# A graph layer's gathers: seven tiles of each block beside the sort in three passes, nine in the block loop

**Profiler page.** How to read it: one execution, slowest core, us unless ns; L and a number is a source line. 1 busy time by engine, 2 the same in 40 slices (tenths; PEclk the granted TensorE clock), 3 DMA queues, 4 the chain that set the end, 5 groups by cost and what they waited for, 6 DMA issues and landing times.

```text
span 1676.4 us, 22464 instructions
## 1 busy us (share of the span) xinstructions
PE 1232.8 (74%) x6271; PEld 984.0 (59%) x6271; DVE 1035.1 (62%) x2696; ACT 541.1 (32%) x1992; POOL 898.1 (54%) x895
## 2 busy tenths in 40 slices
PE   3887576766866766887587677776778776778898
PEld 2676465656765766765365445554455454555787
DVE  8778676586675676463566556665665656666322
ACT  2353244343242443301232232332323222333232
POOL 0476756545455455556666566666666666662000
PEclk8799787888888888967888779888788888889999
DMA  7113334634334334444533334533343433432122
GB/s 234 46 65 59 85 108 115 115 96 118 100 106 111 98 106 111 122 86 112 107 101 98 95 99 112 103 103 105 102 110 95 104 102 104 108 97 52 36 75 71
DMA packets 163422, 166.44 MB, mean 99 GB/s; under 512 B 84677, under 2 KB 135897, under 8 KB 163308
## 3 DMA queue, kind: packets, MB, share of 16 engines
q0 software_dynamic: 39712, 108.02, 24.7%
q1 hardware_dynamic: 102428, 37.71, 9.4%
q10 hardware_dynamic: 21168, 19.35, 3.9%
HBM read 136.86 MB, written 28.14 MB: 98 GB/s over the span
## 4 chain that ended last, share of the span: by engine, by line
PE 38%; DVE 18%; another core or an unknown queue 18%; issue 16%; ACT 8%; DMA 1%; ACTq 1%; SPq 0%; POOL 0%; DVEq 0%; POOLq 0%
PE bank L1724 37%; DVE S L1295 3%; ACT big L1507 3%; DVE big L972 1%; ACT big L1666 1%; DVE neg L1333 1%; DVE lg L1321 1%; DVE hm L1316 1%; DVE ag L1306 1%; DVE pos L1344 1%; DVE bst L1351 1%; ACT ovr L1562 1%; ACT xn L1640 1%; ACT S L1647 1%
## 5 line engine op out<-in xcount | busy, mean ns | idle before, releaser
L837 POOL DMA_INDIRECT rows<-gated_rows_dram,ring_i x516 | 511.5, 991 | 295.9 <-issue 151.8
L1724 PE MATMUL bank<-rows,S 128*128 128x257 f32 (+1 forms) x2254 | 577.9, 397 | 61.2 <-issue 32.0
L1724 PEld LDWEIGHTS bank<-rows,S 128*128 128x128 f32 x2254 | 436.4, 200 | 173.4 <-issue 87.7
L744 POOL DMA_INDIRECT rows<-gated_rows_dram,lg x294 | 288.4, 981 | 236.6 <-PE bank L1724 111.2
L1724 PE MATMUL bank<-big 128*104 128x128 f32 (+3 forms) x1824 | 250.8, 305 | 86.1 <-ACT big L1507 37.5
L1724 PEld LDWEIGHTS bank<-big 128*104 128x104 f32 (+2 forms) x1824 | 246.2, 210 | 93.1 <-issue 90.4
L1724 PE MATMUL bank<-Wxs,xT 128*128 128x512 f32 x196 | 151.0, 914 | 99.1 <-ACT xT L1653 95.8
L1507 ACT ACTIVATE big<-big 128x52 f32<-128x52 bf16 x768 | 180.0, 325 | 14.2 <-ACT ovr L1562 9.4
L1295 DVE TENSOR_SCALAR S<-iota,lof,srec 128x128 f32<-128x128 f32 x588 | 165.4, 356 | 3.0 <-PE bank L1724 2.9
L1306 DVE TENSOR_TENSOR ag<-bank,ovr 128x257 f32<-128x257 f32 x49 | 20.9, 426 | 203.8 <-remote 106.3
L1724 PEld LDWEIGHTS bank<-Wxs,xT 128*128 128x128 f32 x196 | 47.8, 269 | 154.6 <-ACT xT L1653 103.8
(11 more groups left out here) (261 smaller groups left out, 1495.8 us busy)
## 6 DMA issues: line engine op xcount, KB each, us to landing
overflow_sums_dram<-ovr ACTq DMA_DIRECT2D x98, 128.5 KB
rows<-gated_rows_dram,ring_i POOLq DMA_INDIRECT x516
gated_rows_dram<-rows SPq DMA_DIRECT2D x49, 128.5 KB, 2.7
ovr<-overflow_sums_dram SPq DMA_DIRECT2D x49, 128.5 KB
rows<-gated_rows_dram SPq DMA_DIRECT2D x49, 128.5 KB
out_dram<-S SPq DMA_DIRECT2D x48, 128.0 KB, 1.7
rows<-gated_rows_dram,lg POOLq DMA_INDIRECT x294
res<-in_x_dram SPq DMA_DIRECT2D x1, 4352.0 KB
```

What stands on the lines that cost most here:

```text
L744: pool.indirect_dma_start(rows[:, turn(n), :], None, gtab[:, :], bass.IndirectOffsetOnAxis(ap=ring1[:, n:n + 1], axis=0)).then_inc(s_row[t ...
L837: pool.indirect_dma_start(rows[:, slot(b, u), :], None, gtab[:, :], bass.IndirectOffsetOnAxis(ap=ring_i[:, b // CH % 2, n:n + 1], axis=0)) ...
L1724: return nc.tensor.matmul(o, l, r, start=start, stop=stop, skip_group_check=True)
```

**Old kernel.**

| what | value |
|---|---|
| time, median of 3 (range) | 1677.64 us (1671.89 to 1677.91) |
| profiled execution, its time / its span | 1678.17 us / 1676.4 us |
| TensorE busy | 1232.8 us, 74% |
| VectorE busy | 1035.1 us, 62% |
| GpSimd busy | 898.1 us, 54% |
| ScalarE busy | 541.1 us, 32% |
| from 500 to 600 us (sort): TensorE, VectorE, GpSimd busy; granted clock | 68.7, 67.5, 53.5 of 100 us; 0.83 |
| from 1200 to 1400 us (block loop): the same | 147.7, 119.9, 127.4 of 200 us; 0.86 |
| from 1580 to 1620 us (behind the loop): the same | 38.7, 10.2, 0 of 40 us; 1.00 |

**Task.**

```python
support = x @ W                                   # x: layer norm of (6250, 256)
r_D = jax.nn.sigmoid(support @ a2)
gated = r_D * support
msg = gated[col] * edge_values[:, None]
out = jax.ops.segment_sum(msg, row, num_segments=n)
sumnorm = jax.ops.segment_sum(edge_values * r_D[col, 0], row, num_segments=n)
out = out / sumnorm[:, None]
l_D = jax.nn.softplus(out @ a1)
out = jnp.maximum(out, 0.0) + l_D * jnp.minimum(out, 0.0)
out = jax.nn.elu(out)
...
# second layer, on the layer norm of x + out
slice_weights = jax.nn.softmax((x_mid @ W_slice + b_slice) / temp, axis=-1)
slice_norm = slice_weights.sum(axis=2)
slice_token = jnp.einsum('bhnc,bhng->bhgc', fx_mid, slice_weights)
slice_token = slice_token / (slice_norm[..., None] + 1e-05)
...
```

**Patch.** Pass sizes are `KS`. They go from 2 and 4 tiles to 2, 2 and 3, so 343 tiles are summed beside the sort in place of 294, and the block loop has 9 regular tiles a block in place of 10 (`TS`), beside the two that only full blocks need. `GS` says after which group of the sort a pass's tiles are taken as filled, `STARTS` at which group it begins. All else that depends on these is derived.

At the end of the loop, the transposes and logits of the last block go ahead of the weights and sums of the third last; the weights of the last but one are transposed into another PSUM bank; ScalarE copies the transposed weights as soon as they are there, without waiting for the sums; fewer `spin` products are issued; and a transpose of a 1x128 row per pair of heads, with its copy, goes ahead.

```diff
-KS = (2, 4)
+KS = (2, 2, 3)
...
-GS = (4, 10)
+GS = (4, 7, 12)
...
-STARTS = (G1 + 1, 12)
+STARTS = (G1 + 1, 11, 17)
...
+        def turned(b):
+            return after(b, 4, MARKS[0], s_tn)
+
+        def turn_bank(b):
+            return bank[5] if b == LAST - 1 else bank[7]
...
-                if b == LAST:
+                if b == LAST - 1:
                     v.memset(W3[:, :, :], 0.0).then_inc(s_w3z, 1)
...
+            dve.sem_inc(s_mn, 1)
             dve.wait_ge(*summed(LAST))
...
+            dve.wait_ge(s_mn, 3)
+            v.tensor_copy(nbT, bank[6][0:1, :])
             waitmid()
-            v.tensor_copy(MnT[:, 0, :], bank[4][:, :])
-            v.tensor_copy(nbT, bank[6][0:1, :]).then_inc(s_mic, 1)
+            v.tensor_copy(MnT[:, 0, :], bank[4][:, :]).then_inc(s_mic, 1)
...
             def keep(b):
                 n = P if b < LAST else TAIL
-                act.wait_ge(*summed(b))
+                act.wait_ge(*turned(b))
...
+            crossed(LAST)
             expo(LAST - 1)
-            crossed(LAST)
             keep(LAST - 2)
...
                 if b:
-                    pe.wait_ge(s_wc, b)
+                    pe.wait_ge(s_wc, b if b < LAST - 1 else b - 1)
                 for c in range(NP2):
-                    nc.tensor.transpose(bank[7][:, c * P:(c + 1) * P], w[:, c * P:(c + 1) * P], ident[:, :])
+                    t = nc.tensor.transpose(turn_bank(b)[:, c * P:(c + 1) * P], w[:, c * P:(c + 1) * P], ident[:, :])
+                if b + 4 > LAST:
+                    t.then_inc(s_tn, 1)
...
             logits(LAST - 1)
+            cross(LAST)
             turn_weights(LAST - 2)
-            sums(LAST - 2)
-            spin(12, 5)
-            cross(LAST)
+            sums(LAST - 2, 0, 2)
             logits(LAST)
-            spin(6, 5)
+            sums(LAST - 2, 2)
+            spin(2, 1)
             turn_weights(LAST - 1)
             sums(LAST - 1)
-            spin(6, 5)
+            spin(6, 1)
             turn_weights(LAST)
             sums(LAST)
...
             spin(5, 1)
+            pe.wait_ge(s_mn, 2)
+            for c in range(NP2):
+                t = nc.tensor.transpose(bank[6][0:1, c * P:(c + 1) * P], nrm[:, 2, c:c + 1], ident[:, :])
+            t.then_inc(s_mn, 1)
             pe.wait_ge(s_wc, NB)
             pe.wait_ge(s_w3, 16 * len(late))
             waitmic(1, 1)
             for c in range(NP2):
                 for f in range(2):
-                    nc.tensor.transpose(bank[4 + f][:, c * P:(c + 1) * P], Mn[:, c, f * P:(f + 1) * P], ident[:, :])
-                t = nc.tensor.transpose(bank[6][0:1, c * P:(c + 1) * P], nrm[:, 2, c:c + 1], ident[:, :])
+                    t = nc.tensor.transpose(bank[4 + f][:, c * P:(c + 1) * P], Mn[:, c, f * P:(f + 1) * P], ident[:, :])
             t.then_inc(s_mid, 1)
```

More of the change, by code:

```diff
@@ L179, in build @@
         identb = carve(P // 2, BF16)
-        topb = carve(P // 2, BF16)
         iotab = carve(P // 2, BF16)
@@ L195, in build @@
         base2 = [carve(2 * NX, BF16).rearrange("p (h v b) -> p h v b", h=2, b=NX) for k in range(2)]
+        topb = carve(P // 2, BF16)
         same = carve(HC * GC // 2, BF16).rearrange("p (i h j) -> p i h j", h=2, j=HC)
@@ L437, in build @@
         s_M = sem("s_M")
+        s_tn = sem("s_tn")
         s_mid = sem("s_mid")
@@ L1660, in keep @@
                 n = P if b < LAST else TAIL
-                act.wait_ge(*summed(b))
+                act.wait_ge(*turned(b))
                 if n < P:
                     a.copy(swt[:, :, b * P + n:(b + 1) * P],
-                           bank[7][:, :].rearrange("p (c n) -> p c n", n=P)[:, :, n:P])
+                           turn_bank(b)[:, :].rearrange("p (c n) -> p c n", n=P)[:, :, n:P])
                 for c in range(NP2):
-                    m = a.activation(swt[:, c, b * P:b * P + n], bank[7][:, c * P:c * P + n], ACT.Identity, bias=zcol[:, 0:1],
+                    m = a.activation(swt[:, c, b * P:b * P + n], turn_bank(b)[:, c * P:c * P + n], ACT.Identity, bias=zcol[:, 0:1],
                                      accum_out=nacc[:, c, b:b + 1])
```

**After the run.** Run time went up by 2.5%.

| | before | after |
|---|---|---|
| time, median of 10 runs (range) | 1676.81 us (1670.64 to 1684.38) | 1718.1 us (1710.83 to 1726.38) |
| profiled execution: time / span | 1678.17 / 1676.4 us | 1715.61 / 1713.8 us |
| sort and all else, to the first block's sum | 762.9 us | 842.1 us |
| block loop, first block's sum to the last's | 771.0 us | 737.3 us |
| from the last block's sum to the end | 142.5 us | 134.4 us |

The ratio of the times is 1.0247, with a 95% interval of 1.0221 to 1.0274. The change made the kernel 2.5% slower; the time lies above the range of the prediction, which ended at 1688 us. The last three rows are cut where VectorE takes the sum of the first and of the last block out of PSUM. The stage with the sort grew by 79.2 us, the loop shrank by 33.7 us, the end by 8.1 us; together +37.4 us, the difference of the two spans.

The account below looks back on a forecast made before the run. The prediction took GpSimd's gathers to bound the block loop, loosely, and TensorE's sequence to set the sort's stage. Its terms summed as 1677.6 - 58 (loop) + 38 (sort) - 5 (end) = 1653 us, range 1622 to 1688 us.

Parts of the forecast that it names:

- Which engine sets the stage of the sort: Beside the sort: TensorE's sequence sets the stage; GpSimd has room, idling 236.6 us before its 294 gathers.
- The size of TensorE's added work: Beside the sort: 49 more tile products and 49 more identity products, 98 x 397 ns = 39 us.
- ScalarE's added work: Beside the sort: 49 more copies of 371 ns, 18 us, with a store and a load each.
- the amplifier: Beside the sort: waits for reloaded sums amplify part of the added work; no size of their own given.
- I take 58 us: Block loop: one gather less per block saves at most 64 us; 58 us taken, as slots last longer.
- I take 5 us: End of the loop: last block's logits start ahead of a 4.41 us TensorE stretch, a smaller transpose leaves the chain; 5 us.
- strongest way to the other side: Sort's groups stretch with their tiles and lose 70 us, loop gives 50: 1692 us; chance of slower 0.17.
- The likeliest case: Whole kernel: 1653 us, with sort +38, loop -58 and end -5 us; chance of faster by over 0.5% 0.69.

**Why the prediction was wrong.**

The main cause of the measured outcome: a tile costs more beside the sort than it gives back in the loop, and a third pass comes on top. The stage with the sort grew by 79.2 us (762.9 to 842.1 us, to the first block's sum), while the loop gave back 33.7 us (771.0 to 737.3 us) and the end 8.1 us. With seven tiles in two passes the first block's sum still came at 816.6 us, 53.7 us late, and the loop gave back 38.4 us; with a third pass and only six tiles the first sum came at 774.6 us. So the larger part of the 79.2 us belongs to the seventh tile and about 25 us to the third pass on top of it. Counted from group 5 of the sort on, TensorE was busy for 55.7 us more and idle for 24.5 us more; ahead of group 5 the kernel after was 1.0 us shorter.

The prediction took 38 us for the stage with the sort, 58 us back from the loop and 5 us from the end. The first term was 41 us too small and the second 24 us too large. Step by step:

- Which engine sets the stage of the sort. The prediction said TensorE, and that GpSimd has room. This held in the main. With 47 gathers left out, some 45 us of GpSimd's busy time, the first sum came 16.6 us earlier and GpSimd idled the more; so the gathers have a share in the pace.
- The size of TensorE's added work, "98 x 397 ns = 39 us". This is the step that failed first. 397 ns is the mean of one record, and each of these float32 products has two: the page's group of 2254 records is 49 x 18 tiles, 49 own rows and 196 products of the output, 1127 products. The group's busy time by the number of products, 577.9 / 1127 = 0.51 us, gives 50 us for 98; TensorE's busy time in the stage grew by 55.7 us. The mean of overlapping records was taken for the cost of a unit of work. Of TensorE the Trainium skill, "Perfetto Trace Analysis", section "Identifying the Most-Contended Engine", says that the matmul busy share is not a good measure of how close one is to the roofline, because pipelined instructions look smaller in the trace. This trace shows the pipelining, as the records of the group sum to more than its busy time (2254 x 0.397 = 895 us against 577.9 us); what it does to the share no run here shows. The price of 0.51 us is itself rough: 49 identity products added 22.0 us with a third pass alone, at a granted clock of 0.85, and 49 tile products added 40.5 us with a seventh tile alone, at 0.81. The reading of 32 records as 32 products at the end of the loop, twelve idle ones among them, is the same slip: they are 16 products.
- ScalarE's added work, "part hides in idle time, part is amplified", was counted as nothing net: 38 us were taken where the products alone were put at 39. This failed as well. TensorE's idle time grew by 24.5 us, 19.4 us of it in groups 12 to 17, where the middle pass of two tiles a block makes ScalarE evacuate 48 blocks in place of 23, and the two accumulator banks come free only with these evacuations. TensorE's waits for evacuations rose from 15.0 to 58.0 us over the stage, while its waits for ScalarE's work on the sort itself fell from 81.8 to 46.6 us: a good part of the new wait stands where another one stood. The waits that the prediction named as the amplifier, for reloaded sums, came to 9.3 us. It takes both parts of the change: with three passes and six tiles the wait for evacuations was 13.5 us, with two passes and seven tiles 20.7 us. In medians the third pass cost 9.8 us at six tiles (1687.4 against 1677.6) and 30.5 us at seven (1718.1 against 1687.6). ScalarE took copy, store and load back of one block after another, 1.3 us from copy to copy at 441 to 442 us of the kernel after. The Trainium skill, "TensorE: Matmul & The Clock Gate", section "Architectural detail: the array is 16× 32×32, not 1× 128×128", calls ScalarE's queue strictly first in, first out, and this piece of the trace agrees. So a burst of evacuations also stands ahead of its copy for the next group. That the wait is for the evacuations is shown by the trace; that their burst in the middle pass is the reason is argued from their number and from these two runs.
- The loop, "I take 58 us". GpSimd's gathers did shrink by 45.2 us of busy time and 7.5 us of issue, near what was reckoned, but the loop gave 33.7 us. The step that failed is the waits, which were expected to shrink as the slots last for more of a block: they grew from 131.7 to 144.5 us. With the gather of the 17th tile left out, the two loops lie 68.5 us apart. That tile has one slot of its own, free only when the whole block before is summed, and 23 blocks behind the first need it; with nine tiles ahead of it GpSimd comes to it earlier and waits longer. Ahead of these gathers GpSimd idled 2.2 us on average before and 3.2 us after, its issue of 0.3 us included. So up to half of what nine tiles are worth was lost to a slot that the change did not touch. The share is rough: loops of ten tiles took 771.0, 778.0 and 779.3 us in three kernels and loops of nine 737.3, 732.6 and 741.5 us, so the gain is nearer to 39 us than to 34.
- The end, "I take 5 us". It held: 8.1 us in the trace, 5.6 us by the medians with the end changed alone.

The prediction's strongest way to the other side named in kind what happened: the middle third, which evacuates and reloads a block every two tiles, stretches most (148.3 to 195.1 us). It put the sort at +70 us and the loop at -50; they were +79 and -34. The likeliest case took neither number.

What stays open: how the idle time beside the sort divides between evacuations in the way and tiles lying denser, since both two-pass and three-pass variants also move the starts; how much of the difference between the seventh tile and the third pass is the clock granted in each; and why the 17th tile's slot cost the kernel before next to nothing.

**What to carry to other kernels.**

Work moved from one stage to another is priced in each by what limits that stage, and as whole units: divide a group's busy time by the number of pieces of work, not by the number of records, before multiplying (0.51 us a product here, not 0.40). Idle time is not free room: TensorE, the limiting engine beside the sort, was busy for only 405.6 of 577.5 us, and yet 55.7 us more of work made the stage 79.2 us longer. An added pass brings its fixed steps (evacuate, store, load back, re-enter) once per block, and the fewer tiles a pass has, the denser those steps come: 48 evacuations in six groups in place of 23. Before shortening a loop, look for the buffer with the fewest copies. Here, with one tile fewer ahead of it, the idle time before its gather grew from 2.2 to 3.2 us and ate part of the gain.

**What was not expected of the hardware.**

The granted clock does not explain the result: it was 0.82 in the sort's stage both before and after, and 0.85 and 0.84 in the loop. It does differ between variants of the stage, 0.85 with a third pass alone, 0.81 with a seventh tile alone and 0.79 without the reloads, which blurs any split of the 79.2 us.

In the loop, semaphore updates of TensorE's products stand late against their records in some blocks: a product that is recorded as ended at 1211.3 us gave its update at 1220.9 us, and ScalarE and GpSimd went on only then. In the chain of waits such a stretch stands as an unknown queue, as here in the kernel after:

```profile
1209.97 0.39 ACT S L1656
1210.36 10.58 another core or an unknown queue
1220.94 0.02 issue
1220.97 0.38 ACT xT L1662
```

Pieces of that name make 15% of the chain in the stage of the sort before and 23% after; how many of them are of this kind was not looked into. Whether TensorE really stood still there or the update was late was not tested, and no number above rests on it but the split of busy and idle time.
